# A graph network's gathers: one in 64 moved from GpSimd to SyncE, row by row

### What is the reference?

```python
h = jnp.maximum(_layernorm(x, axis=-1), 0.0)
# layer 0
h_all = jnp.einsum('nd,rdf->nrf', h, weight)          # 8 relations
gate_all = jnp.einsum('nd,rdo->nro', h, gate_weight)[..., 0]
msg = h_all[src, rel_type] * norm * jax.nn.sigmoid(gate_all[src, rel_type])[:, None]
x = x + jax.nn.relu(jax.ops.segment_sum(msg, dst, num_segments=n))
...
# layer 1
ef = (jax.nn.relu(edge_attr @ We1 + be1) @ We2 + be2) * jax.nn.sigmoid(ts @ Wt + bt)
msg = jax.nn.relu(jnp.concatenate([x[row], ef], axis=1) @ Wn1 + bn1) @ Wn2 + bn2
x = x + jax.ops.segment_sum(msg, col, num_segments=n) + x
```

### What was edited?

In every fourth round POOL leaves out the last gather of buffer 3, from round 4 on. SP makes it: it loads the 128 indices as one row into `stage_row`, reads them eight at a time into registers, and issues one transfer of one row for each into a staging tile, in three parts of 43, 43 and 42 with the loads of the index blocks between them. When all 128 have landed and the buffer is free, it copies the staging tile to the buffer by a DMA (`copied`). The consumer waits for that too.

```diff
+        def rows_one_by_one(sp, regs, table, row, stage, landed, first, end):
+
+            for at in range(first, end, len(regs)):
+                some = regs[:end - at]
+                sp.load(some, row[0:1, at:at + len(some)])
+                for k, r in enumerate(some):
+                    node = sp.snap(r, min_val=0, max_val=table.shape[0] - 1)
+                    sp.dma_start(stage[at + k:at + k + 1, :], table[bass.ds(node, 1), :]).then_inc(landed[(at + k) % 4], 16)
...
                     def reload(half, r, before):
-                        for b in range(NB):
+                        for b in range(NB - 1 if half == 0 else NB):
                             sp.wait_ge(rows0_in[half * NB + b], 16 * J * before)
                         load(half, r)
+
+                    def load_row(o, landed):
+                        with nc.allow_non_contiguous_dma(reason="a column of indices becomes a row"):
+                            sp.dma_start(stage_row[0:1, :], idx8[:, bass.ds(o * (4 * NB * J) + 5 * NB * J - 1, 1)]).then_inc(landed, 16)
...
+                    def four_rounds(o, first=False):
+
+                        sp.wait_ge(rows0_in[NB - 1], (32 * J - 16) * o + 16 * J)
+                        sp.sem_inc(s["begun"], 1)
+                        sp.wait_ge(copied, 16 * o + 16)
+                        sp.sem_inc(s["begun"], 1)
+                        reload(0, 4 * o + 2, 2 * o + 1)
+                        if first:
+                            sp.wait_ge(copied, 16)
+                        else:
+                            sp.wait_ge(row_in, 16 * o)
+                        sp.sem_inc(s["begun"], 1)
+                        singles(o, 0, 43)
+                        reload(1, 4 * o + 3, 2 * o + 1)
+                        singles(o, 43, 86)
+                        sp.wait_ge(rows0_in[NB - 1], (32 * J - 16) * o + 32 * J)
+                        sp.sem_inc(s["begun"], 1)
+                        reload(0, 4 * o + 4, 2 * o + 2)
+                        singles(o, 86, P)
+                        for k in range(4):
+                            sp.wait_ge(single_in[k], 4 * P * o + 4 * P)
+                        sp.wait_ge(s["chunk_done"], (4 * o + 5) * NB)
+                        sp.dma_start(rows[:, NB - 1, J - 1, :], stage[:, :]).then_inc(copied, 16)
+                    regs = [sp.alloc_register(f"e0_sp_n{k}") for k in range(8)]
                     load(0, 0)
                     load(1, 1)
-                    reload(0, 2, 1)
-                    with sp.Fori(1, (ROUNDS - 1) // 2) as o:
-                        reload(1, 2 * o + 1, o)
-                        reload(0, 2 * o + 2, o + 1)
+                    load_row(0, copied)
+                    four_rounds(0, first=True)
+                    with sp.Fori(1, (ROUNDS - 1) // 4) as o:
+                        load_row(o, row_in)
+                        reload(1, 4 * o + 1, 2 * o)
+                        four_rounds(o)
...
-                            for j in range(J):
+                            for j in range(J - fewer if b == NB - 1 else J):
...
-                    with pool.Fori(0, (ROUNDS - 1) // 2) as o:
-                        one_round(1, 2 * o + 1, o)
-                        one_round(0, 2 * o + 2, o + 1)
+                    with pool.Fori(0, (ROUNDS - 1) // 4) as o:
+                        one_round(1, 4 * o + 1, 2 * o)
+                        one_round(0, 4 * o + 2, 2 * o + 1)
+                        one_round(1, 4 * o + 3, 2 * o + 1)
+                        one_round(0, 4 * o + 4, 2 * o + 2, fewer=1)
...
-                            pe.wait_ge(rows0_in[slot], 16 * J * before + 16 * J)
+                            if slot == NB - 1:
+                                pe.wait_ge(rows0_in[slot], 16 * (J - 1) * before + ((before + 1) >> 1) * 16 + 16 * J)
+                                pe.sem_inc(s["begun"], 1)
+                                pe.wait_ge(copied, (before >> 1) * 16 + 16)
+                            else:
+                                pe.wait_ge(rows0_in[slot], 16 * J * before + 16 * J)
```

More of the change, by code:

```diff
@@ L937, in bass_gnn @@
                 onehot = lend0(NB * J * W).rearrange("p (b j w) -> p b j w", j=J, w=W)
+                stage = lend0(D)
+                stage_row = lend0(P, I32)
                 pairs = pair_tiles(st, "e0", NB, lend0)
@@ L946, in bass_gnn @@
                 stored = [sem(st, f"e0_stored{k}") for k in range(2)]
+                copied, row_in, single_in = sem(st, "e0_copied"), sem(st, "e0_row_in"), [sem(st, f"e0_single_in{k}") for k in range(4)]
                 st.callback(clear_semaphores)
@@ new lines, in singles @@
+                    def singles(o, first, end):
+                        rows_one_by_one(sp, regs, A["table0"], stage_row, stage, single_in, first, end)
+                    def four_rounds(o, first=False):
[20 more added lines that the diff above has]
+                        sp.dma_start(rows[:, NB - 1, J - 1, :], stage[:, :]).then_inc(copied, 16)
@@ L966, in _, with one_round @@
                 @block.gpsimd
                 def _(pool):
-                    def one_round(half, r, before):
+                    def one_round(half, r, before, fewer=0):
                         pool.wait_ge(index_in[half], 16 * before + 16)
@@ L1344, in bass_gnn @@
             msg = sbuf(st, "e1_msg", [P, NB, J, D])
+            stage = square[:, 0, 0, :]
+            stage_row = square[:, 1, 0, :].bitcast(I32)
             win = psum(st, "e1_win", [P, 2, BANK])
@@ L1352, in bass_gnn @@
                 [sem(st, f"e1_{n}{k}") for k in range(2)] for n in ("index_in", "edges_in", "times_in"))
+            copied, row_in, single_in = sem(st, "e1_copied"), sem(st, "e1_row_in"), [sem(st, f"e1_single_in{k}") for k in range(4)]
             st.callback(clear_semaphores)
@@ L1401, in reload @@
                     for b in range(NB):
-                        sp.wait_ge(rows1_in[half * NB + b], 16 * J * before)
+                        if half * NB + b != NB - 1:
+                            sp.wait_ge(rows1_in[half * NB + b], 16 * J * before)
                     sp.sem_inc(s["begun"], 1)
@@ L1411, in _, with load_row @@
                 sp.dma_start(type_i[:, :], A["type_cols"]).then_inc(s["type_in"], 16)
[L1412 to L1415, removed]
+                def load_row(o, landed):
+                    with nc.allow_non_contiguous_dma(reason="a column of indices becomes a row"):
+                        sp.dma_start(stage_row[0:1, :], A["src_cols"][:, bass.ds(o * (4 * NB * J) + 5 * NB * J - 1, 1)]).then_inc(landed, 16)
@@ new lines, in singles, with four_rounds @@
+                def singles(o, first, end):
+                    rows_one_by_one(sp, regs, A["table1"], stage_row, stage, single_in, first, end)
+                def four_rounds(o, first=False):
+                    sp.wait_ge(rows1_in[NB - 1], (32 * J - 16) * o + 16 * J)
+                    sp.sem_inc(s["begun"], 1)
+                    sp.wait_ge(copied, 16 * o + 16)
+                    sp.sem_inc(s["begun"], 1)
+                    reload(0, 4 * o + 2, 2 * o + 1)
+                    if first:
+                        sp.wait_ge(copied, 16)
+                    else:
+                        sp.wait_ge(row_in, 16 * o)
+                    sp.sem_inc(s["begun"], 1)
+                    singles(o, 0, 43)
+                    reload(1, 4 * o + 3, 2 * o + 1)
+                    singles(o, 43, 86)
+                    sp.wait_ge(rows1_in[NB - 1], (32 * J - 16) * o + 32 * J)
+                    sp.sem_inc(s["begun"], 1)
+                    reload(0, 4 * o + 4, 2 * o + 2)
+                    singles(o, 86, P)
+                    for k in range(4):
+                        sp.wait_ge(single_in[k], 4 * P * o + 4 * P)
+                    sp.wait_ge(s["z"], (4 * o + 3) * NB)
+                    sp.dma_start(rows[:, NB - 1, J - 1, :], stage[:, :]).then_inc(copied, 16)
@@ L1417, in _, with one_round @@
+                regs = [sp.alloc_register(f"e1_sp_n{k}") for k in range(8)]
+                load_row(0, copied)
+                four_rounds(0, first=True)
+                with sp.Fori(1, (ROUNDS - 1) // 4) as o:
+                    load_row(o, row_in)
+                    reload(1, 4 * o + 1, 2 * o)
+                    four_rounds(o)
             @block.gpsimd
             def _(pool):
-                def one_round(half, r, before, first):
+                def one_round(half, r, before, first=False, fewer=0):
@@ L1431, in _ @@
                 one_round(1, 1, 0, True)
[L1432 to L1435, removed]
+                one_round(0, 2, 1)
+                one_round(1, 3, 1)
+                one_round(0, 4, 2, fewer=1)
+                with pool.Fori(1, (ROUNDS - 1) // 4) as o:
+                    one_round(1, 4 * o + 1, 2 * o)
+                    one_round(0, 4 * o + 2, 2 * o + 1)
+                    one_round(1, 4 * o + 3, 2 * o + 1)
+                    one_round(0, 4 * o + 4, 2 * o + 2, fewer=1)
             @block.tensor
```

(8 more changed lines are left out.)

### What did one profiled run look like?

How to read it: one execution, slowest core, us unless ns; L and a number is a source line. 1 busy time by engine, 2 the same in 40 slices (tenths; PEclk the granted TensorE clock), 3 DMA queues, 4 the chain that set the end, 5 groups by cost and what they waited for, 6 DMA issues and landing times. The chain is left out here.

```text
span 6187.7 us, 90962 instructions
## 1 busy us (share of the span) xinstructions
PE 4668.2 (75%) x25783; PEld 3120.9 (50%) x25784; DVE 2616.5 (42%) x6115; ACT 1481.8 (24%) x2918; POOL 3148.6 (51%) x3332
## 2 busy tenths in 40 slices
PE   6455555555555568888888888888899799999998
PEld 3444444444444445555555555556444444444444
DVE  7666666666666554444444444444322300000000
ACT  5211111111111143333333333333111210111000
POOL 3677777777777757777777777775000000000000
PEclk9555555555555578888888888887799899999999
DMA  7233333332233334434444444442444355555554
GB/s 243 92 95 94 95 95 95 94 94 85 83 94 95 105 102 134 134 124 134 134 127 131 134 130 128 134 134 80 154 154 154 114 194 193 189 191 186 193 195 150
DMA packets 337570, 817.59 MB, mean 132 GB/s; under 512 B 126812, under 2 KB 147855, under 8 KB 321281
## 3 DMA queue, kind: packets, MB, share of 16 engines
q1 hardware_dynamic: 218218, 516.64, 24.9%
q0 software_dynamic: 105568, 215.74, 12.8%
q10 hardware_dynamic: 13696, 84.07, 3.6%
HBM read 701.15 MB, written 114.23 MB: 132 GB/s over the span
## 5 line engine op out<-in xcount | busy, mean ns | idle before, releaser
L974 POOL DMA_INDIRECT parts<-scratch_table,parts x1616 | 1525.4, 944 | 553.8 <-issue 491.8
L1426 POOL DMA_INDIRECT parts<-scratch_table,parts x1616 | 1537.8, 952 | 501.6 <-issue 478.7
L186 PE MATMUL e_win<-parts 128*128 128x64 f32 x3232 | 783.0, 424 | 985.2 <-DMA parts<-scratch_table,parts 980.2
L186 PEld LDWEIGHTS e_win<-parts 128*128 128x128 f32 x3232 | 720.2, 328 | 1055.7 <-issue 1024.6
L1797 PE MATMUL c_sums<-ring,parts 128*128 128x512 bf16 (+1 forms) x3822 | 790.2, 368 | 21.1 <-ACT parts L2093 17.7
L1534 DVE TENSOR_TENSOR parts<-e_p,parts 128x512 f32<-128x512 f32 x404 | 279.4, 691 | 1157.1 <-PE e_p L1477 963.2
L186 PEld LDWEIGHTS e_win<-e_onehot,e_msg 128*128 128x128 f32 x3232 | 478.6, 212 | 247.8 <-issue 217.5
L1797 PEld LDWEIGHTS c_sums<-ring,parts 128*128 128x128 bf16 x3822 | 361.7, 98 | 429.9 <-issue 26.9
L223 DVE TENSOR_SCALAR parts<-e_iota,dst_rel,weight 128x64 f32<-128x64 f32 x1616 | 443.1, 336 | 254.8 <-issue 254.2
L1457 PE MATMUL e_p<-h,we 64*128 64x512 f32 x808 | 282.7, 782 | 351.8 <-DMA h<-in_edge_T 347.7
L1464 PE MATMUL e_p<-parts,we 128*128 128x512 f32 x808 | 521.4, 733 | 1.7 <-DVE parts L1541 1.5
(11 more groups left out here) (267 smaller groups left out, 4632.5 us busy)
## 6 DMA issues: line engine op xcount, KB each, us to landing
ring<-scratch_counts SPq DMA_DIRECT2D x336, 896.0 KB, 4.7
h<-in_time_rows SPq DMA_DIRECT2D x101, 1024.0 KB
parts<-scratch_table,parts POOLq DMA_INDIRECT x3232, 2.5
h<-in_edge_T SPq DMA_DIRECT2D x101, 512.0 KB, 4.0
scratch_counts<-h ACTq DMA_DIRECT2D x12, 3136.0 KB
scratch_counts<-type_mem ACTq DMA_DIRECT2D x12, 3136.0 KB
scratch_table<-type_mem SPq DMA_DIRECT2D x33, 512.0 KB, 2.7
scratch_table<-parts SPq DMA_DIRECT2D x16, 512.0 KB
```

The source lines that it names most:

```text
L186: last = nc.tensor.matmul(win[:, 0:W], rows[:, j, :], onehot[:, j, :], start=(j == 0), stop=(j == J - 1))
L974: pool.indirect_dma_start(rows[:, half * NB + b, j, :], None, A["table0"], bass.IndirectOffsetOnAxis(ap=staged[:, half, b * J + j:b * J + ...
L1426: pool.indirect_dma_start(rows[:, half * NB + b, j, :], None, A["table1"], bass.IndirectOffsetOnAxis(ap=staged[:, half, b * J + j:b * J + ...
```

### What were the times without the change?

| | |
|---|---|
| time, median of 3 | 6185.78 us |
| profiled execution | 6189.56 us, span 6187.7 us |
| layer 0, first to last gather | 178.2 to 2194.8 us |
| layer 1, first to last gather | 2258.3 to 4287.2 us |
| POOL busy | 3148.6 us (51%), 3332 instructions |
| PE busy | 4668.2 us (75%) |
| DVE busy | 2616.5 us (42%) |
| ACT busy | 1481.8 us (24%) |
| SP queue: packets, share of 16 DMA engines' span | 218218, 24.9% |
| POOL queue: packets, share | 105568, 12.8% |

### What was predicted before the run?

POOL's serial gathers were taken to bound both edge layers; 50 fewer at 1.248 us save 62 us, and SP's cycles of 74 and 78 us just fit under POOL's 78.6, giving 6128 us, range 6115 to 6430.

### What happened to the run time?

Run time went up by 12.4%.

The kernel with the change takes 6957.53 us (median; 6936.78 to 6960.75) against 6189.0 us of the kernel before on the same chips. The ratio is 1.1237, 95% interval 1.1225 to 1.1249: 768.5 us slower.

A forecast was written before the change was run, and what follows sets the result against it.

The forecast's parts named there:

- the whole worth of the 50 gathers: Both edge layers: 25 gathers fewer on POOL in each, 50 x 1.248 = 62 us, all on the path if SP keeps pace.
- POOL bounds both layers, and a gather is worth 1.248 us: Both edge layers: POOL issues 1616 gathers each, one after another, (1525.4 + 491.8)/1616 = 1.248 us per gather; other engines follow.
- Where the threshold lies: SP against POOL, per four rounds: SP fits if its cycle stays under POOL's 63 x 1.248 = 78.6 us.
- The cost of one row, 0.52 us, 66.6 us for 128: SP's single rows: 0.25 + 0.13 + 0.14 = 0.52 us each, 66.6 us for 128, an estimate.
- its term for the register load: SP's register loads: 0.14 us per register, as loading eight raised a DVE gap from 0.23 to 1.35 us.
- The gap of VectorE: DVE's gap, grown from 0.23 to 1.35 us by loading eight registers, taken as the price of SP's loads.
- The issue of a row, 0.38 us without the load: SP's single rows: the terms 0.25 and 0.13 us, estimated from small transfers with fixed and computed addresses.
- The rest of the cycle, 7 us and 11 us: SP's reloads, row of indices, last landing and copy: some 7 us in layer 0, 11 us in layer 1.
- The sum: SP's whole cycle per four rounds: 74 us in layer 0 and 78 us in layer 1, just under 78.6.
- The way to the other side, a row of 0.60 us that makes POOL wait for index blocks: SP's cycle about 84 and 88 us, 25 x (4 + 8) us more, about 6480 us; chance of slower 0.41.

### Why was the prediction wrong?

The forecast was 6128 us, faster by nearly the whole worth of the 50 gathers taken from POOL; measured were 6957.53 us, outside the range of 6115 to 6430.

- *The main cause.* SP's own serial work for one exchanged gather sets the pace: 96.4 us per four rounds in layer 0 and 95.4 in layer 1, against 78.6 us that POOL needs for its 63 gathers. POOL waits for index blocks, which the same queue loads between the rows: 902.8 us, where the kernel before waited 71.2. With 32 of the 128 rows left out, in the same order and with the same copy, SP fits and the kernel takes 6131.75 us; with all 128 rows, in parts of 40, 40 and 48, but 13 of 16 register loads left out it takes 6129.11 us.
- *POOL bounds both layers, and a gather is worth 1.248 us.* Right. Whenever SP fitted, the time fell by 58 to 61 us, close to the 62 forecast, and the gathers that stayed kept their 943 to 953 ns.
- *Where the threshold lies.* Right: the text put it at an SP cycle of 78.6 us, with POOL waiting for index blocks beyond it, and that is the wait that came.
- *The cost of one row, 0.52 us, 66.6 us for 128.* This is the step that failed, and most of all its term for the register load. It was taken as 0.14 us per register from a gap of VectorE, hence 17.9 us per cycle. Summed in the trace, the loads take 29.4 us per cycle in layer 0 (670.5 of the 2200 us from 300 to 2500) and 25.8 us in layer 1 (595.7 of the 2200 us from 2800 to 5000). A load of eight registers took 0.78 us where its first word was a multiple of eight, and 1.92 us where it began three or six words past one. Parts that begin at rows 43 and 86 put ten of 18 loads there. With parts of 40, 40 and 48 rows the kernel took 6380.48 us; with the same parts and the row of indices three words further, 7233.23 us. The gap of VectorE didn't price a load: it grew by 1.12 us, but the load of eight registers in it took 0.615 us in the trace of the kernel before, and by its index in the kernel it began at a multiple of eight words:

```profile
L929 DVEq TENSOR_LOAD <-record x1: 615/615/615, 2150.7 to 2150.7; - x1
```

- *The issue of a row, 0.38 us without the load.* Too low, and lower than the rows it was read from: 0.28 us from one start to the next with a fixed address, and a gap longer by 0.15 us with a computed one, make 0.43. With 0.43 the same sum gives about 80 and 84 us, over the 78.6 that POOL needs, and so a slower kernel. It is 0.41 us undisturbed: 218 ns of issue, and the rest register arithmetic and gaps. 40 rows took 16.83 to 16.95 us in the kernel with 13 of 16 loads left out, 0.42 each. Over 128 rows some 4 to 5 us of SP's cycle.
- *The rest of the cycle, 7 us and 11 us.* Too low. In layer 1 of the changed kernel the three stretches between parts take 4.02, 4.25 and 10.50 us by its timeline, some 14 us without the first load of each part. In layer 0 rows and their landing were slower while a store of 3136 KB of counts was under way: with parts of 40, 40 and 48 rows the last 48 took 29.69 us where 24.0 were due. And SP stands for about 2.5 us at the end of each turn of its loop before the next instruction runs, where the shorter loop of the kernel before took 0.12 us; packets of instructions on one queue rise from 37 to 305. By the Trainium skill (Runtime: NRT & Kernel Launch, Instruction fetch mechanics) a taken branch whose target isn't in the window of fetched pages has to wait for that page. The trace fits that, but no run here took the wait away.
- *The sum.* The cycle was 22.4 us longer than the forecast 74 us in layer 0 and 17.4 us longer than 78 in layer 1. The loads are 11.5 and 7.9 us of that, the issue of rows 4 to 5 us in each, and the rest of the cycle what remains, about 6 and 5 us. The loads are not the whole of it: with parts of 40, 40 and 48 rows they took 14.5 and 12.4 us per cycle, less than the 17.9 of the forecast, and still the cycle was 85.0 and 83.4 us, more than the 79.9 us of the kernel before, and the kernel 3.04% slower. The other two terms were short by enough to spoil the gain.
- *The way to the other side, a row of 0.60 us that makes POOL wait for index blocks.* Its mechanism was the one that happened, but its price was too low and gave 6480 us. The cycle was 12.4 and 7.4 us longer than the 84 and 88 us that it assumed, and an overrun is paid 25 times in each layer.

The same section of the Trainium skill's page (Runtime: NRT & Kernel Launch, Instruction fetch mechanics) gives about 200 ns per register for loads of registers, even in bulk. Here, from a tile in SBUF, a load of eight that begins off a multiple of eight took 1.92 us, 0.24 us per register; one that begins on it took 0.78 us, 0.10 us per register. The figure lies between the two.

### What carries over to other kernels?

When work moves from a bottleneck engine to an idle one, add up the receiver's whole serial cycle, addresses, register loads, waits for landing and the turn of its loop, and leave it slack; an overrun is paid in every turn, while the gain is capped. If the receiver also feeds the bottleneck engine (here with index blocks), its lateness comes back at once as a wait there. On SP, load registers in blocks of eight that begin at a multiple of eight words, and choose the split of the work by that. Read the price of an instruction from its own duration: a gap of another engine holds more than the one instruction.

### What did the runs show of the hardware that was not expected?

A register load of SP from a tile costs 0.78 us for eight words at a multiple of eight, and 1.92 us at three or six words past one; other places were not measured. Three registers took 928 ns from word 40 and 926 ns from word 83. Neither of these runs across a multiple of eight words, while every long load does. So the runs don't tell whether the beginning matters or the crossing, nor why.

The issue of a single row on SP took up to 982 ns instead of 218 while 3136 KB that ACT had issued were on their way. The two were seen together throughout layer 0 (with parts of 40, 40 and 48 rows, 145 of its 152 rows over 300 ns lie within a store); no run took the store away.
